# A selective-scan block whose phase 1 gets another order: earlier front steps, whole-group image loads and new roots

## The chip, the cores and the metric

The kernel runs on one core of a Trainium2 chip. The metric is the device time of one execution in microseconds (us). TensorE (PE), VectorE (DVE), ScalarE (ACT), GpSimd (POOL) and SyncE (SP) each take a queue of their own in order and meet at semaphores.

## What is computed

```
h = patches(x) @ W.T + b + pos_emb            # x 64x3x96x96 -> 64 images x 36 patches of 768 -> 192
a = layernorm(h)
delta = softplus(a @ W_dt @ W_dtp + b_dt)     # rank 48
delta = delta * rsqrt(mean(delta**2) + 1e-6) * rms_scale
delta = 5.00005 + 4.99995 * tanh((delta - 5.00005) / 4.99995)
A_bar = (1 + half) / (1 - half)               # half = 0.5 * delta * A, 16 states per channel
B_bar = sqrt(delta) * B_sel / (1 - half)
s[t] = A_bar * s[t-1] + B_bar * 0.5 * (a[t] + a[t-1])    # scan over the 36 patches of an image
h = h + sum_n(C_sel * s[t]) + D_param * a
g = layernorm(h)
h = h + sum of 4 experts of 32 (top 2 of 4 groups, top 2 of 8 in each), 192 -> 768 -> gelu -> 192
```

Everything is float32. An image is 6 rows of 6 patches; a row of patches is a strip.

## The kernel before

Block 1 does all but the experts, block 2 the experts; block 2 is not touched.

**Tiling.** Block 1 takes the strips in Q = 3 groups of two, so that a tile has 128 partitions: 64 images times 2 strips. A tile holds WP = 6 patches side by side (6 x 192 = 1152 numbers a partition). The recurrence of a group has STEPS = 12 patch steps, and each step two halves, so 24 slots (HS) for each group, numbered `k` below.

**The front of a group** makes from the images what the recurrence needs. Its steps carry a slot number `i` in each engine's own function `front(q, i)`. SyncE brings an image piece into one of two buffers of `x_in` (`image`, L192); ScalarE rearranges it into `x_p` (L463). TensorE transposes a patch, 6 transposes in banks MA and MB (`patch`, L605, L617), ScalarE evacuates them to `xt` (L474, L475), TensorE multiplies by the patch weights (`embed`, L620, L624), VectorE adds to `h` (L879), in which GpSimd has put position and bias (L356). These are slots 5 to 10. Then the layer norm: statistics on VectorE, logarithm and exponential on ScalarE for the reciprocal root (L478, L480, slot 12), GpSimd's `centre` (L370), ScalarE's `xn` (L484), the shift matmul (L641, slot 14), transposes (`turn`, L628, slots 15 and 16), the matmul for delta, B and C (`raw`, L672, slots 16 and 17) and their evacuation (L497 to L499). Softplus: exponential and logarithm on ScalarE (L502, L504, slot 17), two sums on GpSimd (L395, L398, slot 18), the last one, `dl`, on VectorE (L911, slot 20). The delta norm on ScalarE: six squares (L508), logarithm and exponential (L511, L513), six tanh (L517, slot 21), then logarithm, `hi`, and square root (L521, L523, L524, slot 22). `lo` and `ub` are GpSimd's (L412, L418). SyncE moves `hi`, `lo` and `ub` to other partitions (`rows_in`, L238). The C columns of the outflow come from 16 matmuls with the banded weights `w_c` (L667, slot 18) and are spread by VectorE.

**A slot of the recurrence.** TensorE makes the inflow of the next half step (`inflow`, L703) from `b_diag`, which GpSimd builds per step (`diagonal`, L367), up to two `log_decay` matmuls (L691) into bank LN, each evacuated by ScalarE's tanh (`decay`, L533), and the outflow of two half steps ago (L723). VectorE does the state (L932, L940) and the output sum (L950). Decays of a pair of steps are made one pair ahead, in slots 0 to 19; the eight of the first pair of a group come in one piece ahead of its loop.

**The order.** In a loop over `q` and `k` each engine's queue has, written by hand, the recurrence's slot of group q, then `back(q - 1, k)` (second layer norm, routing, rank), then `front(q + 1, k)`. On TensorE (`log_decay` starts at L680):

```
for q in range(Q):
    for k in range(HS):
        inflow(n_ + 1)
        patch(q + 1, k - 5)                     # slots 5 to 10
        log_decay(pair, c)
        outflow(n_ - 2)
        log_decay(pair, c + 1)
        back(q - 1, k)
        front(q + 1, k)
        embed(q + 1, k - 5)                     # slots 5 to 10
    for c in range(8):
        log_decay(PAIRS * (q + 1), c)
    inflow(HS * (q + 1))
```

The front of group 0 runs alone, as the set-up. Ahead of it stand the turning of the patch weights and the product of the two delta weights (L594 to L601, evacuated by ScalarE). The back of group 2 runs alone as the tail; TensorE has filler matmuls in it (`warm`, L817, L820), 8, 11 and 5 behind its steps 10, 13 and 23.

## Time and profile before

| | us |
|---|---|
| median of 3 runs | 1098.72 |
| lowest, highest | 1096.55, 1098.8 |
| the profiled execution, its own time | 1108.32 |
| its span, first to last instruction | 1106.3 |
| TensorE busy | 881.3 (80%), mean granted clock 0.879 |
| TensorE weight loads | 738.2 (67%) |
| GpSimd busy | 374.5 (34%) |
| ScalarE busy | 349.5 (32%) |
| VectorE busy | 312.3 (28%) |

Busy times are sums over the whole span, and block 2 takes half of it. A stage has to be read by itself. The granted clock is a share of full speed: 1.00 is 2.4 GHz and 0.50 is 1.2 GHz.

### The profile page before, as it was taken

The numbers are of one execution on the slowest core, as the hardware profiler recorded it, in microseconds if no ns is written. First come the engines' busy times: TensorE is split into PE (matmuls) and PEld (weight loads), VectorE is DVE, ScalarE is ACT, GpSimd is POOL, SyncE is SP. The second block draws the span as 40 slices with busy tenths as digits, with TensorE's granted clock in tenths as the row PEclk, the third lists the DMA queues.
The fourth block names the chain that finished last, engine by engine and source line by source line (L and its number), as shares of the span: only waits on it lengthen the run. The fifth ranks groups of instructions, "written<-read, shape, count | busy, mean of one in ns | idle before, by whom it ended". The sixth has DMA issues, their size and how long they took to land.

```text
span 1106.3 us, 18370 instructions
## 1 busy us (share of the span) xinstructions
PE 881.3 (80%) x5722; PEld 738.2 (67%) x5723; DVE 312.3 (28%) x919; ACT 349.5 (32%) x738; POOL 374.5 (34%) x320
## 2 busy tenths in 40 slices
PE   1561778857679737988778899989999999999994
PEld 1451455533456524655477899889999898898994
DVE  4111425344245527683561000000100000000100
ACT  2255424654435365422142122112222121221220
POOL 6024200522003231100033345344445444444553
PEclk9985689867798768987959999999999999999998
DMA  7301410005000050010602334883524666544324
GB/s 149 97 1 41 106 29 1 1 11 131 6 1 1 7 122 7 1 27 21 197 22 65 58 69 84 223 208 59 127 44 103 145 146 145 124 108 98 46 40 102
DMA packets 61104, 82.19 MB, mean 74 GB/s; under 512 B 8625, under 2 KB 46594, under 8 KB 61026
## 3 DMA queue, kind: packets, MB, share of 16 engines
q1 hardware_dynamic: 43202, 61.51, 20.9%
q0 software_dynamic: 17856, 20.07, 11.1%
q8 instruction: 28, 0.46, 0.2%
q14 instruction: 18, 0.15, 0.0%
HBM read 60.55 MB, written 14.86 MB: 68 GB/s over the span
## 4 chain that ended last, share of the span: by engine, by line
PE 21%; DMA 18%; issue 7%; DVE 3%; ACT 1%; DVEq 0%; POOLq 0%; POOL 0%; ACTq 0%
DMA acc_dram<-ys,ixs 14%; PE ps L1287 9%; PE ps L1280 5%; PE ps L1281 4%; DMA xg<-rows_dram,ixg 4%; PE ps L1258 1%; DVE same_blk L1150 1%; PE ps L1273 1%; DVE is_row L1383 1%; ACT is_blk L1206 1%; PE ps L1247 0%; PE ps L1274 0%; DVE ixs L1409 0%; POOL acc_dram L1178 0%; DVEq L1402 0%
## 5 line engine op out<-in xcount | busy, mean ns | idle before, releaser
L1178 POOL DMA_INDIRECT acc_dram<-ys,ixs x92 | 146.0, 1587 | 245.0 <-DVE ixg L1410 140.7
L1280 PE MATMUL ps<-xa,w1a 128*128 128x128 f32 x1104 | 216.9, 277 | 5.8 <-issue 4.5
L1287 PE MATMUL ps<-w,ht 128*128 128x192 f32 x1104 | 206.0, 338 | 10.7 <-issue 4.9
L1281 PE MATMUL ps<-xb,w1b 65*128 65x128 f32 x1104 | 213.5, 274 | 0.0
L1287 PEld LDWEIGHTS ps<-w,ht 128*128 128x128 f32 x1104 | 184.0, 196 | 20.3 <-issue 19.9
L1236 ACT ACTIVATE ht<-ps 128x768 f32<-128x768 f32 x92 | 74.5, 810 | 385.0 <-PE ps L1281 385.0
L1280 PEld LDWEIGHTS ps<-xa,w1a 128*128 128x128 f32 x1104 | 169.8, 191 | 12.9 <-issue 11.1
L1407 DVE TENSOR_SCALAR ys<-ps,xg 128x192 f32<-128x192 f32 x92 | 38.4, 418 | 461.3 <-PE ps L1287 253.3
L1281 PEld LDWEIGHTS ps<-xb,w1b 65*128 65x128 f32 x1104 | 167.4, 191 | 0.0
L533 ACT ACTIVATE a_t<-ps,cols 128x384 f32<-128x384 f32 x144 | 83.4, 579 | 193.6 <-PE ps L691 191.8
L691 PE MATMUL ps<-l_row,sel 96*128 96x384 f32 x144 | 75.1, 521 | 78.3 <-DMA l_row<-lo 43.1
L691 PEld LDWEIGHTS ps<-l_row,sel 96*128 96x128 f32 x144 | 31.8, 221 | 123.0 <-ACT a_t L533 62.1
L1157 POOL DMA_INDIRECT xg<-rows_dram,ixg x96 | 95.0, 989 | 34.3 <-issue 28.9
L367 POOL TENSOR_TENSOR b_diag<-mask,u_row 128x512 f32<-128x512 f32 x36 | 37.7, 1055 | 164.7 <-PE ps L703 148.4
L703 PE MATMUL ps<-u_row,b_diag 64*128 64x192 f32 x576 | 79.4, 399 | 7.8 <-DVE s_t L940 7.3
L932 DVE TENSOR_TENSOR ps<-ps,s_t 128x384 f32<-128x384 f32 x140 | 71.4, 554 | 44.5 <-PE ps L703 43.9
L940 DVE TENSOR_TENSOR s_t<-ps,a_t 128x384 f32<-128x384 f32 x144 | 72.8, 545 | 29.2 <-PE ps L703 28.7
L703 PEld LDWEIGHTS ps<-u_row,b_diag 64*128 64x128 f32 x576 | 56.4, 220 | 24.7 <-issue 23.3
L723 PE MATMUL ps<-s_t,c_diag 128*32 128x192 f32 x576 | 69.1, 368 | 3.0 <-DVE h L950 2.9
L624 PE MATMUL ps<-w_t,xt 128*128 128x192 f32 x216 | 47.3, 377 | 25.6 <-ACT xt L475 25.6
L624 PEld LDWEIGHTS ps<-w_t,xt 128*128 128x128 f32 x216 | 41.4, 220 | 30.5 <-ACT xt L475 30.5
L723 PEld LDWEIGHTS ps<-s_t,c_diag 128*32 128x32 f32 x576 | 30.6, 118 | 27.4 <-issue 16.5
(233 smaller groups left out, 860.0 us busy)
## 6 DMA issues: line engine op xcount, KB each, us to landing
w<-in_L_ffn_W SPq DMA_DIRECT2D x32, 576.0 KB
w1a<-in_L_ffn_W SPq DMA_DIRECT2D x32, 384.0 KB
x_in<-in_x SPq DMA_DIRECT2D x36, 192.0 KB, 3.5
w1b<-in_L_ffn_W SPq DMA_DIRECT2D x32, 192.0 KB
u_row<-ub SPq DMA_DIRECT2D x18, 156.0 KB, 3.4
rows_dram<-row SPq DMA_DIRECT2D x6, 336.0 KB, 3.7
h<-in_L_tok_pos_emb SPq DMA_DIRECT2D x6, 288.0 KB
l_row<-xt SPq DMA_DIRECT2D x12, 144.0 KB, 3.3
```

The costliest lines, as they stand in the source:

```text
L533: act.activation(a_t[:, pair % 2, :, hh, half, j2 * D:(j2 + 1) * D], ps[:, LN, 0:2 * D].rearrange("p (t d) -> p t d", t=2), ACT.Tanh, scal ...
L624: last = pe.matmul(ps[:, MB, 0:D], xt[:, g % 2, j * 128:(j + 1) * 128], w_t[:, j, :], start=(j == 0), stop=(j == NCH - 1), skip_group_chec ...
L691: pe.matmul(ps[:, LN, 0:2 * D], sel[:, 2 * hh + j2, :], l_row[:, half, slot:slot + 2, :].rearrange("p t d -> p (t d)"), start=True, stop=T ...
L703: last = pe.matmul(ps[:, 2 * hh + half, j2 * D:(j2 + 1) * D], b_diag[r, step % BDR, 8 * (2 * hh + j2):8 * (2 * hh + j2) + 8, :].rearrange( ...
L723: last = pe.matmul(ps[o:o + 32, YB, 0:D], c_diag[:, 2 * tt + half, 2 * hh + j2, :], s_t[:, step % 3, hh, half, j2 * D:(j2 + 1) * D], start ...
L940: dve.tensor_tensor(s_t[:, step % 3, hh, half], parts[half], a_t[:, pair % 2, step % 2, hh, half], ALU.mult).then_inc(s["s"], 1)
L1157: pool.indirect_dma_start(xg[:, j, :], None, rows_dram, bass.IndirectOffsetOnAxis(ixg[:, j:j + 1], 0))\
L1178: pool.indirect_dma_start(acc_dram, bass.IndirectOffsetOnAxis(ixs[:, j:j + 1], 0), ys[:, j, :], None, compute_op=ALU.add).then_inc(s["adde ...
L1236: act.activation(ht[:, j % 2, :].rearrange("p (b m) -> p b m", b=2), ps[:, b:b + 2, 0:MH], ACT.Gelu)\
L1280: pe.matmul(dst, w1a[:, k, c * 128:(c + 1) * 128], xa[:, x, :], start=True, stop=False)
L1281: last = pe.matmul(dst, w1b[:, k, c * 128:(c + 1) * 128], xb[:, x, :], start=False, stop=True)
L1287: last = pe.matmul(ps[:, b, 0:D], ht[:, x, c * BLK:(c + 1) * BLK], w2[:, k, c, :], start=(c == 0), stop=(c == MC - 1))
```

## The change

Block 1 only. In words:

- **Images.** `x_in` has six buffers. The 12 transfers of a group are issued together, those of group 0 right behind the patch weights, those of group q + 2 once group q + 1 is rearranged. Position and bias come behind them on a semaphore of their own (`pos_in`). `x_p` is one patch, and ScalarE rearranges one patch a slot (`split`).
- **Embeddings** stand in slots 1 to 6. In the set-up two sets of banks take turns. In the loops the two decays of a slot stand ahead of the patch evacuation on ScalarE, and the embedding is last of the slot's matmuls on TensorE, ahead of `back` and `front`.
- **Delta weight product**: behind the six embeddings of the set-up (`weights`), evacuated by ScalarE behind the six `xn`.
- **Roots.** All nine reciprocal roots (three fronts, three delta norms, three backs) are a GpSimd `pow` with exponent -0.5 over 128 x 6. ScalarE's logarithms and exponentials for them are gone. Ahead of softplus and ahead of the logarithm of slot 20 ScalarE loads one table that has both functions. The listing of ScalarE's queue has 30 table loads before and 14 after.
- **Front slots**: normalization 12 to 7 and 8, shift 14 to 10, transposes 15 and 16 to 11 and 12, delta matmuls to 12 and 13, softplus 17 to 14, C columns 18 to 15, sums 18 to 16, `dl` 20 to 17, squares 21 to 18, tanh 21 to 19, logarithm, `hi` and square root 22 to 20, `lo` from GpSimd slot 22 to VectorE slot 20, `ub` 22 to 21. Back steps move one to three slots.
- **C columns.** The 16 matmuls of 96 columns with `w_c`, and the 16 copies that built it, are gone. GpSimd multiplies C by a mask (`c_wide`, in the buffer of `x_p`), and 6 matmuls of 16 columns with `sel_r` follow.
- **Decays of the next group's first pair** stand in slots 22 and 23, in banks LN, MA and MB in turn, with two outflows between them; GpSimd's first diagonal of the group is in slot 23.
- The filler matmuls of the tail are gone. `lo`, `combt` and `c_wide` share buffers that exist.

The core of the diff:

```diff
-        w_c = sb("w_c", [128, 2, 8, 128])
+        sel_r = sb("sel_r", [128, 16])
...
-        x_in = sb("x_in", [TP, 2, PATCH * IMG // 2])
-        x_p = sb("x_p", [TP, WP, FLAT])
-        x_flat = x_p[:].rearrange("p g f -> p (g f)")
-
-        def strip(i):
-
-            return x_flat[:, i * WP * D:(i + 1) * WP * D].rearrange("p (g d) -> p g d", g=WP)
-
-        ex, lg, w1, dl = strip(0), strip(1), strip(2), strip(3)
+        x_in = sb("x_in", [TP, NCH, PATCH * IMG // 2])
+        x_p = sb("x_p", [TP, FLAT])
+        c_wide = x_p[:].rearrange("p (g b n) -> p g b n", g=WP, b=8)
+        combt = x_p[0:NE, :].rearrange("p (g n) -> p g n", g=WP)
+        work = sb("work", [TP, 4, WP, D])
+        ex, lg, w1, dl = (work[:, i] for i in range(4))
+        lo = w1
...
+        def banks(q, g):
+
+            if q == 0:
+                return (MA, MB, 2) if g % 2 == 0 else (0, 1, 3)
+            return (MA, MB, MB)
+
+        def decays(q, k):
+
+            pair = PAIRS * q + k // 4 + 1
+            if k < HS - 4:
+                return [(pair, k % 4 * 2), (pair, k % 4 * 2 + 1)]
+            if k >= HS - 2 and q + 1 < Q:
+                return [(pair, 4 * (k - HS + 2) + i) for i in range(4)]
+            return []
+
+        def decay_bank(pair, c):
+
+            return (LN, MA, MB)[c % 3] if pair % PAIRS == 0 else LN
...
-            def image(i):
-
-                q, j = divmod(i, NCH)
-                if i >= 2:
-                    sp.wait_ge(s["x_split"], i - 1)
-                for th in range(2):
-                    sp.dma_start(x_in[64 * th:64 * th + 64, i % 2, :], strips[2 * q + th][j % 2][j // 2]).then_inc(s[f"x_loaded{i % 2}"], 16)
+            def images(q):
+
+                if q > 0:
+                    sp.wait_ge(s["x_split"], WP * q)
+                for j in range(NCH):
+                    for th in range(2):
+                        sp.dma_start(x_in[64 * th:64 * th + 64, j, :], strips[2 * q + th][j % 2][j // 2]).then_inc(s["x_loaded"], 16)
...
-            image(0)
-            image(1)
-            load(b_in[:], t["L0_tok_b"].partition_broadcast(TP))
+            images(0)
...
-            def centre(q, which, r, spread, done, roots):
+            def centre(q, which, r, spread, done):
 
                 pool.wait_ge(s[spread], q + 1)
+                pool.tensor_scalar(rs[:, r], mv[:, which, :, 1], 1e-5, None, ALU.add).then_inc(s[done], 1)
                 pool.tensor_scalar(nb[:, which], mv[:, which, :, 0], -1.0, None, ALU.mult).then_inc(s[done], 1)
-                pool.wait_ge(s[roots], 2 * q + 2)
-                pool.wait_ge(s[done], 2 * q + 1)
+                pool.wait_ge(s[done], 4 * q + 2)
+                pool.tensor_tensor(rs[:, r], rs[:, r], power[:], ALU.pow).then_inc(s[done], 1)
+                pool.wait_ge(s[done], 4 * q + 3)
                 pool.tensor_tensor(nb[:, which], nb[:, which], rs[:, r], ALU.mult).then_inc(s[done], 1)
...
+                if i == 14:
+                    if q == 0:
+                        pool.wait_ge(s["set_dve"], 3)
+                    pool.wait_ge(s["rl"], 3 * (q + 1))
+                    pool.wait_ge(s["patch_t"], WP * (q + 1))
+                    wide = [TP, WP, 8, NST]
+                    pool.tensor_tensor(c_wide, bc[:, :, NST:2 * NST].unsqueeze(2).to_broadcast(wide),
+                                       mask_r[:].unsqueeze(1).unsqueeze(3).to_broadcast(wide), ALU.mult).then_inc(s["c_wide"], 1)
...
+                    pool.wait_ge(s["ss"], q + 1)
+                    pool.tensor_scalar(ss[:], ss[:], HALF * HALF / D, HALF * HALF * 1e-6, ALU.mult, ALU.add).then_inc(s["rsd"], 1)
+                    pool.wait_ge(s["rsd"], 2 * q + 1)
+                    pool.tensor_tensor(rs[:, 1], ss[:], power[:], ALU.pow).then_inc(s["rsd"], 1)
...
+                    if k == HS - 1 and q + 1 < Q:
+                        diagonal(STEPS * (q + 1))
...
+            def split(q, g):
+
+                if g == 0:
+                    act.wait_ge(s["x_loaded"], 32 * NCH * (q + 1))
+                    if q > 0:
+                        act.wait_ge(s["ccol_pe"], q)
+                else:
+                    act.wait_ge(s["patch_t"], q * WP + g)
+                act.activation(x_p[:].rearrange("p (n v) -> p n v", v=PATCH),
+                               x_in[:].rearrange("p j (n w) -> p (j n) w", w=IMG)[:, :, PATCH * g:PATCH * g + PATCH], ACT.Copy).then_inc(s["x_split"], 1)
+
+            def patch_out(q, g):
+
+                act.wait_ge(s["patch_t"], q * WP + g + 1)
+                if q > 0 and g < 2:
+                    act.wait_ge(s["l_in0"], 64 * q)
+                    act.wait_ge(s["l_in1"], 64 * q)
+                if q > 0 or g >= 2:
+                    act.wait_ge(s["emb"], q * WP + g - 1)
+                a, b, _ = banks(q, g)
+                act.activation(xt[:, g % 2, 0:512], ps[:, a, :], ACT.Copy).then_inc(s["patch_c"], 1)
+                act.activation(xt[:, g % 2, 512:FLAT], ps[:, b, 0:256], ACT.Copy).then_inc(s["patch_c"], 1)
...
-                    act.activation(lnv[:, 1], ss[:], ACT.Ln, scale=1.0 / D, bias=cols[:, 2:3]).then_inc(s["rsd"], 1)
-                    act.wait_ge(s["rsd"], 2 * q + 1)
-                    act.activation(rs[:, 1], lnv[:, 1], ACT.Exp, scale=-0.5, bias=cols[:, 5:6]).then_inc(s["rsd"], 1)
+                if i == 19:
...
-                    for kc, p in ((0, 128), (1, 64)):
-                        for b in range(8):
-                            last = pe.matmul(ps[:, MA, 0:96], w_c[0:p, kc, b, :],
-                                             xnt[0:p, kc].rearrange("p g (r b) -> p g r b", b=8)[:, :, :, b],
-                                             start=(kc == 0 and b == 0), stop=(kc == 1 and b == 7), skip_group_check=True)
+                    pe.wait_ge(s["c_wide"], q + 1)
+                    for g in range(WP):
+                        last = pe.matmul(ps[:, MA, 16 * g:16 * g + 16], c_wide[:, g].rearrange("p b n -> p (b n)"), sel_r[:], start=True, stop=True,
+                                         skip_group_check=True)
                     last.then_inc(s["ccol_pe"], 1)
...
+                if pair % PAIRS == 0 and c > 2:
+                    pe.wait_ge(s["a"], n_ - 2)
+                elif n_ >= 1 and (pair % PAIRS > 0 or c == 0):
                     pe.wait_ge(s["a"], n_)
-                pe.matmul(ps[:, LN, 0:2 * D], sel[:, 2 * hh + j2, :], l_row[:, half, slot:slot + 2, :].rearrange("p t d -> p (t d)"),
+                if pair % PAIRS == 0 and c in (1, 2):
+                    pe.wait_ge(s["cc"], q + 1)
+                    pe.wait_ge(s["rl"], 3 * (q + 1))
+                    if q > 1:
+                        pe.wait_ge(s["res"], 3 * (q - 1))
+                pe.matmul(ps[:, decay_bank(pair, c), 0:2 * D], sel[:, 2 * hh + j2, :], l_row[:, half, slot:slot + 2, :].rearrange("p t d -> p (t d)"),
...
-                    if q + 1 < Q and 5 <= k <= 10:
-                        patch(q + 1, k - 5)
-                    pair, c = PAIRS * q + k // 4 + 1, k % 4 * 2
-                    if k < HS - 4:
-                        log_decay(pair, c)
+                    embeds = q + 1 < Q and 1 <= k <= WP
+                    if embeds:
+                        patch(q + 1, k - 1)
+                    todo = decays(q, k)
+                    if todo:
+                        log_decay(*todo[0])
                     if n_ >= 2:
                         outflow(n_ - 2)
-                    if k < HS - 4:
-                        log_decay(pair, c + 1)
+                    for pair, c in todo[1:]:
+                        log_decay(pair, c)
+                    if embeds:
+                        embed(q + 1, k - 1)
                     if q > 0:
                         back(q - 1, k)
                     if q + 1 < Q:
                         front(q + 1, k)
-                        if 5 <= k <= 10:
-                            embed(q + 1, k - 5)
                 if q + 1 < Q:
-                    for c in range(8):
-                        log_decay(PAIRS * (q + 1), c)
```

How instructions move. First ScalarE's queue in loop 0, from the exponential of softplus on (the names: `x_p` holds ex, lg, w1 and dl before, `work` after; `a_t` are decays). Before:

```order
L502 ACTIVATE x_p<-x_p 128x1152
L504 ACT_TABLE_LOAD
L504 ACTIVATE x_p<-x_p 128x1152
L533 ACT_TABLE_LOAD
L533 ACTIVATE a_t<-ps,cols 128x2x192 x4
L508 ACTIVATE x_p,ss<-x_p 128x192 x6
L511 ACT_TABLE_LOAD
L511 ACTIVATE lnv<-ss,cols 128x6
L513 ACT_TABLE_LOAD
L513 ACTIVATE rs<-lnv,cols 128x6
L517 ACTIVATE x_p<-x_p,cols,rs 128x192 x6
L521 ACT_TABLE_LOAD
```

The same stretch after:

```order
L539 ACT_TABLE_LOAD
L540 ACTIVATE work<-work 128x1152
L544 ACTIVATE work<-work 128x1152
L571 ACT_TABLE_LOAD
L571 ACTIVATE a_t<-ps,cols 128x2x192 x8
L548 ACTIVATE work,ss<-work 128x192 x6
L571 ACTIVATE a_t<-ps,cols 128x2x192 x2
L554 ACTIVATE work<-work,cols,rs 128x192 x6
L558 ACT_TABLE_LOAD
```

The logarithm has no load of its own, eight decays in place of four stand between it and the squares, two more between squares and tanh, and the two small steps and their loads are gone.

Second, TensorE's queue at the end of loop 0, from the inflow of slot 22 on. Before, with what each row waits for:

```order
L703 MATMUL ps<-u_row,b_diag 128x192 [waits s,bd]
L703 MATMUL ps<-u_row,b_diag 128x192 x3
L723 MATMUL ps<-s_t,c_diag 32x192 [waits ye,s]
L723 MATMUL ps<-s_t,c_diag 32x192 x3
L723 MATMUL ps<-s_t,c_diag 32x192 [waits s]
L723 MATMUL ps<-s_t,c_diag 32x192 x3
L691 MATMUL ps<-l_row,sel 128x384 [waits a,l_in0]
L691 MATMUL ps<-l_row,sel 128x384 [waits a] x7
L703 MATMUL ps<-u_row,b_diag 128x192 [waits s,bd]
```

After:

```order
L769 MATMUL ps<-u_row,b_diag 128x192 [waits s,bd]
L769 MATMUL ps<-u_row,b_diag 128x192 x3
L757 MATMUL ps<-l_row,sel 128x384 [waits a,l_in0]
L789 MATMUL ps<-s_t,c_diag 32x192 [waits ye,s]
L789 MATMUL ps<-s_t,c_diag 32x192 x3
L757 MATMUL ps<-l_row,sel 128x384 [waits rl,cc] x2
L757 MATMUL ps<-l_row,sel 128x384 [waits a] x2
L789 MATMUL ps<-s_t,c_diag 32x192 [waits s]
L789 MATMUL ps<-s_t,c_diag 32x192 x3
L757 MATMUL ps<-l_row,sel 128x384 [waits a] x3
L769 MATMUL ps<-u_row,b_diag 128x192 [waits s,bd]
```

The first decay stands ahead of the last two outflows; before, all eight stood behind them, each behind the tanh of the one before.

Third, TensorE in the set-up. Before:

```order
L589 MATMUL ps<-ident,a_t 128x96 x12
L594 MATMUL ps<-ident,wdt 48x128
L595 MATMUL ps<-ident,wdt 48x64
L597 MATMUL ps<-ident,a_pad 96x96 x2
L600 MATMUL ps<-wdtp,wdt_t 128x192
L601 MATMUL ps<-wdtp,wdt_t 64x192
L617 MATMUL ps<-ident,x_p 128x128 x6
L624 MATMUL ps<-w_t,xt 128x192 x6
```

After:

```order
L633 MATMUL ps<-ident,a_t 128x96 x12
L670 MATMUL ps<-ident,x_p 128x128 x12
L682 MATMUL ps<-w_t,xt 128x192 x6
L670 MATMUL ps<-ident,x_p 128x128 x6
L682 MATMUL ps<-w_t,xt 128x192 x6
...
L682 MATMUL ps<-w_t,xt 128x192 x12
L640 MATMUL ps<-ident,wdt 48x128
L641 MATMUL ps<-ident,wdt 48x64
L643 MATMUL ps<-ident,a_pad 96x96 x2
L647 MATMUL ps<-wdtp,wdt_t 128x192
L648 MATMUL ps<-wdtp,wdt_t 64x192
L701 MATMUL ps<-xn,to_high 128x192
```

The product of the delta weights stood ahead of the first patch and now stands between the last embedding and the shift, and each patch's transposes go ahead of the embedding of the one before.

## Rows read from the trace of the kernel before

**Rows 1.** Windows by stage: start:end, length, busy time of five engines, granted clock, DMA share, GB/s

```profile
0.00:117.78 117.78, 47.47 (x208) 37.34 (x210) 25.53 (x56) 45.44 (x89) 44.05 (x62) 0.83 0.35 79
117.78:262.40 144.62, 106.50 (x605) 73.91 (x606) 57.20 (x134) 66.40 (x123) 33.58 (x23) 0.76 0.14 34
262.40:420.00 157.60, 112.80 (x675) 80.36 (x675) 72.37 (x181) 74.07 (x141) 33.98 (x25) 0.79 0.14 35
420.00:502.20 82.20, 72.08 (x496) 43.63 (x495) 64.76 (x157) 32.64 (x60) 9.90 (x11) 0.89 0.06 16
502.20:538.40 36.20, 30.74 (x109) 19.39 (x109) 12.55 (x42) 7.57 (x19) 0.43 (x2) 0.84 0.15 38
538.40:1106.30 567.90, 511.70 (x3635) 483.61 (x3635) 79.93 (x350) 123.40 (x307) 252.56 (x197) 0.94 0.46 105
```

**Rows 2.** Windows of the set-up: first transfers, delta weight product, eight first decays

```profile
3.00:15.00 12.00, 2.18 (x12) 1.89 (x12) 3.78 (x3) 1.93 (x6) 9.48 (x30) 1.00 1.04 245
20.59:24.45 3.86, 3.28 (x10) 1.72 (x10) 3.86 (x5) 0.86 (x4) 3.76 (x2) 1.00 0.00 0
107.67:117.78 10.11, 5.41 (x8) 2.28 (x9) 0.00 (x0) 4.06 (x7) 3.08 (x3) 0.50 0.82 180
```

**Rows 3.** Timeline of the set-up: start, length, engine, line, operation, idle before it

```profile
20.69 7.77 POOL L356 TENSOR_TENSOR h<-h,b_in 128x1152 f32<-128x1152 f32 x3 [4.59 <-DMA b<-in_L_ffn_b]
...
36.60 1.51 PE L617 MATMUL ps<-ident,x_p 128*128 128x128 f32 x6 [12.73 <-ACT x_p L463]
...
44.86 2.22 PE L624 MATMUL ps<-w_t,xt 128*128 128x192 f32 x12 [0.96 <-ACT xt L475]
46.91 1.05 PE L617 MATMUL ps<-ident,x_p 128*128 128x128 f32 x6
...
63.38 0.36 DVE L879 TENSOR_TENSOR h<-ps,h 128x192 f32<-128x192 f32 x1 [3.44 <-PE ps L624]
...
66.74 0.21 POOL L376 TENSOR_TENSOR nb<-nb,rs 128x6 f32<-128x6 f32 x1 [1.57 <-ACT rs L480]
...
69.77 1.01 PE L641 MATMUL ps<-xn,to_high 128*128 128x192 f32 x2 [6.43 <-ACT xn L484]
```

**Rows 4.** Windows of single slots: first embedding (loops 0, 1), another embedding, plain, softplus

```profile
135.31:146.88 11.57, 8.61 (x37) 6.29 (x36) 1.82 (x5) 4.07 (x7) 0.00 (x0) 0.62 0.31 83
277.77:294.48 16.71, 8.96 (x36) 6.63 (x37) 2.06 (x5) 9.06 (x16) 1.21 (x2) 0.61 0.00 0
294.48:301.43 6.95, 5.52 (x37) 4.24 (x37) 2.48 (x6) 1.92 (x4) 1.06 (x1) 0.95 0.02 4
184.90:187.27 2.37, 2.37 (x18) 1.37 (x19) 2.37 (x10) 1.16 (x2) 0.00 (x0) 1.00 0.01 3
211.56:225.22 13.66, 9.17 (x50) 8.12 (x49) 0.76 (x1) 6.92 (x9) 5.44 (x3) 0.69 0.01 1
```

**Rows 5.** Timeline of loop 0: ScalarE's roots, and TensorE in the softplus slot

```profile
187.97 1.28 ACT L478 ACT_TABLE_LOAD   x1
189.27 0.30 ACT L478 ACTIVATE lnv<-mv,cols 128x6 f32<-128x6 f32 x1
...
218.12 0.69 PE L691 MATMUL ps<-l_row,sel 96*128 96x384 f32 x1 [4.49 <-ACT a_t L533]
218.61 7.00 PE L667 MATMUL ps<-xnt,w_c 128*128 128x96 f32 x31
```

**Rows 6.** Windows from `dl` to the first decay of loop 1, and of its eight decays

```profile
231.67:250.86 19.19, 5.59 (x49) 3.32 (x45) 7.83 (x16) 14.32 (x27) 7.81 (x3) 0.68 0.14 31
250.86:262.40 11.54, 6.84 (x16) 3.71 (x18) 0.00 (x0) 4.64 (x8) 3.08 (x3) 0.50 0.72 157
```

**Rows 7.** Timeline: `dl` and `lo` at the end of loop 0, the count in the tail

```profile
231.67 1.35 DVE L911 TENSOR_TENSOR x_p<-x_p 128x1152 f32<-128x1152 f32 x1
...
245.12 2.61 POOL L412 TENSOR_TENSOR lo<-x_p,xt 128x1152 fp32r<-128x1152 f32 x1 [9.39 <-ACT xt L523]
...
528.12 0.26 PE L754 MATMUL ps<-mask,tri 128*128 128x224 bf16 x1
```

More of the change, by code:

```diff
@@ L84, in tower @@
         mask8 = sb("mask8", [128, 8])
+        power = sb("power", [128, WP])
+        mask_r = sb("mask_r", [128, 8])
         is_low = sb("is_low", [96, 1])
@@ L230, in _ @@
             sp.dma_start(acc_dram[TOK:TOK + BLK, :], zero[:, 0:D]).then_inc(s["pad_set"], 16)
-            for i in range(2, NCH + 2):
-                image(i)
+            images(1)
             sp.wait_ge(s["a_in"], 2)
@@ L280, in results @@
                     sp.dma_start(by_strip(acc_dram, q, th), hb(q)[64 * th:64 * th + 64]).then_inc(s["stored"], 16)
+            rows_in(0, 0)
+            rows_in(0, 1)
             for q in range(Q):
-                rows_in(q, 0)
-                rows_in(q, 1)
                 if q + 1 < Q:
-                    for i in range(2, NCH + (2 if q + 2 < Q else 0)):
-                        image(NCH * (q + 1) + i)
                     next_row(q)
+                    if q + 2 < Q:
+                        images(q + 2)
+                    rows_in(q + 1, 0)
+                    rows_in(q + 1, 1)
                 if q > 0:
@@ L431, in _ @@
                         front(q + 1, k)
-            back(Q - 1, 4)
+            back(Q - 1, 5)
         @block.scalar
@@ L566, in _ @@
                 for k in range(HS):
-                    pair, c = PAIRS * q + k // 4 + 1, k % 4 * 2
-                    if k < HS - 4:
+                    for pair, c in decays(q, k):
                         decay(pair, c)
-                        decay(pair, c + 1)
+                    if q + 1 < Q and 1 <= k <= WP:
+                        patch_out(q + 1, k - 1)
                     if q > 0:
@@ L760, in back @@
                     last.then_inc(s["cnt_pe"], 1)
-                    weights(0)
-                if i == 22:
+                    weights_turn(0)
+                if i == 19:
                     pe.wait_ge(s["rk"], 2 * q + 2)
-                    weights(1)
-                if i == 23:
-                    for f in range(3):
+                    weights_turn(1)
+                if i in (20, 21):
+                    for f in ((0, 1) if i == 20 else (2,)):
                         if f == 2:
@@ L780, in weights @@
                 last.then_inc(s["comb_t"], 1)
+            patch(0, 0)
+            for g in range(WP):
+                if g + 1 < WP:
+                    patch(0, g + 1)
+                embed(0, g)
+            weights()
             for i in range(HS):
-                if 5 <= i <= 10:
-                    patch(0, i - 5)
-                    embed(0, i - 5)
                 front(0, i)
@@ L815, in _ @@
             outflow(HS * Q - 1)
-            def warm(count):
-                for _ in range(count):
-                    pe.matmul(ps[:, 0, 0:384], ident[:], w_t[:, 0:2, :].rearrange("p j d -> p (j d)"), start=True, stop=True, skip_group_check=True)
-            idle = {10: 8, 13: 11, 23: 5}
             for i in range(HS):
                 back(Q - 1, i)
-                warm(idle.get(i, 0))
         @block.vector
@@ L1027, in routing @@
                     link(dve.tensor_tensor(split(mask[:, 0:WP, :]), pick[:, :, 1:GE, :], chosen, ALU.mult))
-            for i in range(HS):
-                if 5 <= i <= 10:
-                    embedded(0, i - 5)
+            for g in range(WP):
+                embedded(0, g)
+                front(0, g + 2)
+            a_rows_in()
+            for i in range(8, HS):
                 front(0, i)
```

318 lines of the change are left out of this document (157 added, 161 removed).

## The prediction

> **What bounds the kernel now.** I read the busy time by stages first [rows 1]. The program has two blocks. The second, with the experts, takes 567.9 us and no line of it is touched. The first takes 538.4 us: a set-up of 117.8, two recurrence loops of 144.6 and 157.6 in which the front of the next strip group is threaded through 24 slots, a third loop of 82.2 without a front, and a tail of 36.2. In the two long loops TensorE is busy for 106.5 and 112.8 us at a mean granted clock of 0.76 and 0.79 of full speed, and no other engine for half the time. So no engine is the bound there: order is. Each engine takes its queue in order, and one late step holds all 24 slots.
>
> Four kinds of holding show. In the set-up, the first patch transposes start only at 36.60, released by a ScalarE rearrangement that waited for image transfers [rows 3]. In the loops a plain slot (two decays, inflow, outflow) takes 2.37 us and one with an embedding 6.95 [rows 4]; but the first embedding slot takes 11.57 in loop 0 and 16.71 in loop 1, and the slot of the softplus 13.66 [rows 4]. Inside that one TensorE waits 4.49 us for a decay of ScalarE, and then does 7.00 us of matmuls with `w_c` [rows 5]. Last, 19.19 us pass from the softplus sum to the first decay of the next loop, and 11.54 more for eight decays that alternate with ScalarE in one bank [rows 6].
>
> **The set-up.** All 12 image transfers are now issued ahead of everything else but the patch weights. A third of the images is 2.36 MB (64 x 3 x 96 x 96 numbers of 4 bytes, over 3) and the weights are 0.59 MB (192 x 768 numbers); at the 245 GB/s that the queue moved from 3 to 15 us, 2.95 MB take 12 us, so the images are there at about 15 [rows 2]. The position rows and the bias (1.87 MB, each of 36 rows written to 64 partitions) come behind them, at about 23, and GpSimd's addition, 7.77/3 = 2.6 us, ends near 25.6 [rows 3]; until then the third embedding waits. Today six embeddings take from 36.60 to 63.38, 4.5 us each with their waits; two sets of banks in turn leave their transposes and matmuls, 1.05 + 2.22 = 3.3 us [rows 3], my estimate. First h at about 25.8, the last at about 37.4, against 63.38 [rows 3]: -26.0. Then three edits. The root of the variance leaves ScalarE: before, two table loads and two small steps (2 x (1.28 + 0.30), some 3.1 us in a loop; [rows 5]); now four small GpSimd steps, such as the one of 0.21 [rows 3]: -1.1, as the first load was hidden here. The product of the two delta weights, a chain of 3.86 us that used to lie in front of the images [rows 2], now stands behind the six normalizations, of which about 2.9 are uncovered: +2.9. So the shift matmul, today at 69.77 [rows 3], comes near 45.6: -24.2. From there the chain has the same steps; `lo` goes from GpSimd (2.61 us) to VectorE (1.35 for such a size) [rows 7], less a little for the second power: -1.0. The eight decays use three banks, so they are paced by a cold matmul of 0.69 us [rows 5] and not by matmul plus tanh: 10.11 [rows 2] to 5.6, -4.5. **Set-up: -30.**
>
> **The two long loops.**
> - Softplus slot: the 16 matmuls of 96 columns become 6 of 16 columns behind a GpSimd multiply of 768 elements, which at 2.61 us for 1152 [rows 7] is 1.7 and lies beside ScalarE's table loads of 1.28 us each, its exp and its log. The 4.49 us wait stays. 7.00 us become at most 6/16 of that, 2.6, and at least about 0.6; I take 1.5. With what cold clock goes along, about -5 each: **-10.**
> - Layer norm roots off ScalarE: three times 3.1 us (one front in each loop, one back in loop 1): **-9.**
> - Embedding slots: six of 6.95 plus 3 us for a cold first one. Loop 0: 11.57 less 6.95 less part of the cold, -3, and four slots ahead of it that carried image rearrangements, -3. In loop 1 16.71 less 9.95 is 6.8, of which 3.1 were counted: -3.7, and -2. The rearrangement of the next patch (one, into a single buffer) sits behind the patch evacuation, beside an embedding of 2.2 us. **-12.**
> - The end of the chain: the sum `dl` moves from slot 20 to slot 17, so three more slots lie beside the chain: -8. Two of four loads and two small steps leave it (-3.2), `lo` gives -1.3, the decays -3.6 of 11.54 (TensorE now does two outflows between them). Against this, the squares stand behind the decays of slot 18 on ScalarE and the tanh behind those of slot 19 (+5), VectorE waits at slot 20 for `hi`, with the states of slots 21 to 23 behind it (+1), and in loop 1 two evacuations of routing weights come in between (+2 once). -9 a loop: **-18.**
>
> The third loop loses one root, -3; the tail -1. Leaving out the filler matmuls of the tail is set at nothing: what they hold up now (the count starts at 528.12, [rows 7]) and what a colder clock costs the last short matmuls are each near 1 us. GpSimd's power is in no row. The nearest is 0.21 [rows 3]; I take 0.5 and allow 3, nine times, for the range. The sum is -30 - 49 - 4 = -83, rounded to -84 since cold stretches shrink with the waits. Against the profiled span of 1106.3 (its run 1108.3) that is about 1022 (1024); against the median of 1098.7, **1015**.
>
> One rule bears on the size. In this trace a table load is a row of 1.28 us and the next activation starts 0.02 behind it, with no hole ahead of it [rows 5]. The listing has 30 loads before and 14 after, and I priced each at 1.3. The Trainium skill ("ScalarE: Activation LUTs", What ACT_TABLE_LOAD costs) adds a drain of about 1.38 us to each switch; by it the sum would be some 20 us larger. The rows disagree with it.
>
> **Rivals.**
> 1. The chain merely moves. In the loops the delta chain is bound by ScalarE's queue whatever slot it starts in: squares, tanh, log, exp and 48 decays share it, and ScalarE is busy for 66 of 144.6 us only, which speaks against. If the three slots and half of the embedding gain do not come, the loops give 27 in place of 49: 1037 to 1045. Chance 0.17.
> 2. The clock comes along. The loops ran at 0.76 and 0.79, plain slots at 1.00, the eight decays at 0.50. Were TensorE fed well enough to stay at 2.4 GHz rather than 1.2, about a tenth of its 219 busy microseconds goes too: 985 to 995. Against it: the waits for ScalarE stay. 0.15.
> 3. Each table switch costs more than its row. If it were double, 2.6 us, 16 fewer give 21 us more: 994. The 0.02 us gaps speak against it. 0.02. The skill's page named above is the one that says so.
> 4. Slower than before: the power on GpSimd. All nine (three fronts, three delta norms, three backs) lie on or near the path, and nothing else can run while the normalization waits. At t us each the time is 1015 + 9(t - 0.5); it passes 1098.7 at t = 9.8 us. For it: no row shows this operation, and it stands on the slowest elementwise engine. Against: six elements a partition, where another operation takes 0.21 [rows 3]. 0.04, time 1110.
> 5. The images do not come sooner: if 12 transfers at once land at 25 us rather than 15, the set-up loses 8 and the time is 1023, inside my range; 0.02 of their own.
>
> **Numbers.** My forecast has 0.60 (999 to 1032), the rest as above. The range 994 to 1040 holds it, rival 5, two thirds of rival 2, and half of rival 1, about 0.8; an allowance of 2 us for each power lies in it too. A difference of 0.2%, 2.2 us, is what this kernel's measurements can tell from none (its three runs lie 2.3 apart). Only rival 4 is not faster: faster 0.95, the same 0.01, slower 0.04.
>
> **What the profile after would show.** Images loaded by about 15 us and last h near 37; shift matmul near 46; first inflow near 88 and not 117.8. Loops of 118 and 132 us, a third of 79, a tail of 35, the second block unchanged at 568 within 3. Softplus slot near 9 us; from the first decay of the new loop to its second inflow 8 us. GpSimd's power row under 1 us. I am wrong if the loops stay above 130 and 145, if a power takes more than 3 us, or if the second block moves by more than 5.

## The result and the profile after

The changed kernel took 1036.84 us (median of 3 runs, 1023.83 to 1037.15) against 1098.72: ratio 0.9404, 95% interval 0.9292 to 0.9517. Measured again in six runs beside eleven of the kernel before, it took 1029.47 us (1024.71 to 1034.78) against 1101.86: ratio 0.9332, interval 0.9291 to 0.9373. The change gives 62 to 72 us. The forecast, 1015 us, was a gain of 84 us and so too large; its range, 994 to 1040, holds both medians. One of the six runs of the kernel with its roots back on ScalarE, 1054.9 us, fell in a slower state and is left out below.

The profiled execution has a span of 1035.4 us, where the prediction had about 1022. Its stages, in windows with the columns of [rows 1] and cut at the same events:

```profile
0.00:90.82 90.82, 39.91 (x188) 34.22 (x189) 18.74 (x39) 41.14 (x84) 45.04 (x66) 0.77 0.51 112
90.82:211.18 120.36, 95.60 (x584) 67.02 (x586) 58.69 (x135) 59.17 (x114) 37.64 (x29) 0.84 0.19 46
211.18:345.54 134.36, 108.56 (x655) 75.22 (x655) 76.95 (x182) 64.23 (x129) 38.00 (x31) 0.83 0.09 19
345.54:424.86 79.32, 68.49 (x495) 42.75 (x493) 65.36 (x157) 28.29 (x55) 11.69 (x13) 0.93 0.12 34
424.86:463.50 38.64, 16.40 (x61) 12.98 (x62) 12.55 (x41) 5.87 (x16) 2.04 (x4) 0.54 0.13 34
463.50:1035.40 571.90, 515.71 (x3635) 488.76 (x3635) 79.99 (x350) 123.45 (x307) 251.81 (x197) 0.93 0.46 105
```

| stage, us | before | after | difference | forecast of it | after, second profile |
|---|---|---|---|---|---|
| set-up | 117.8 | 90.8 | -27.0 | -30 | 90.4 |
| loop 0 | 144.6 | 120.4 | -24.3 | -49 for both loops | 119.5 |
| loop 1 | 157.6 | 134.4 | -23.2 | | 130.5 |
| third loop | 82.2 | 79.3 | -2.9 | -3 | 81.3 |
| tail | 36.2 | 38.6 | +2.4 | -1 | 38.6 |
| block 2 | 567.9 | 571.9 | +4.0 | 0 | 567.2 |

The two loops together gave 47.5 us against the 49 of the prediction's sum. (Its list of stages at the end, with loops of 118 and 132 us, adds up to 52, so it does not agree with its own sum; the sum made the forecast.) Block 1 is 75 us shorter, where the sum had 83. Of the 8 us that are missing, 3.4 are the tail's and 3.0 the set-up's. Block 2, in which no instruction differs, took 559.4 to 571.9 us in the fourteen profiles of this study. A single span is not to be read closer than that, and the stages of block 1 are what tells experiments apart. They move as well: loop 1 of the same kernel took 134.4 and 130.5 us, the third loop 79.3 and 81.3.

The timeline of the set-up after, to be held against [rows 3]:

```profile
16.02 0.84 ACT L492 ACTIVATE x_p<-x_in 128x768 f32<-128x768 f32 x1 [7.68 <-DMA x_in<-in_x]
...
24.16 7.84 POOL L373 TENSOR_TENSOR h<-h,b_in 128x1152 f32<-128x1152 f32 x3 [7.88 <-DMA h<-in_L_tok_pos_emb]
...
37.36 0.36 DVE L932 TENSOR_TENSOR h<-ps,h 128x192 f32<-128x192 f32 x1 [1.20 <-PE ps L682]
...
39.92 1.36 POOL L394 TENSOR_TENSOR rs<-rs,power 128x6 f32<-128x6 f32 x1
...
47.07 1.01 PE L701 MATMUL ps<-xn,to_high 128*128 128x192 f32 x2 [0.63 <-ACT w_all L513]
...
71.53 1.34 POOL L443 TENSOR_TENSOR rs<-ss,power 128x6 f32<-128x6 f32 x1
72.95 1.28 ACT L554 ACT_TABLE_LOAD   x1 [2.27 <-POOL rs L443]
74.24 2.73 ACT L554 ACTIVATE work<-work,cols,rs 128x192 f32<-128x192 f32 x6
...
85.49 3.90 PE L757 MATMUL ps<-l_row,sel 96*128 96x384 f32 x8 [23.43 <-DMA l_row<-work]
...
90.82 2.61 PE L769 MATMUL ps<-u_row,b_diag 64*128 64x192 f32 x14 [1.43 <-POOL b_diag L385]
```

The images are there at 16, the last h stands at 37.7, the eight decays take 5.3 us and not 10.1. Two rows differ from the forecast: a power over six elements a partition takes 1.33 to 1.36 us where 0.5 was taken, and here the table that tanh needs is loaded only behind the wait for the power (72.95, after 2.27 us of idle time).

Windows of slots in the changed kernel: a plain embedding slot, the first one of loop 0, the first one of loop 1, the softplus slot (slot 15 now, with the matmuls of the C columns), and from `dl` to the first decay of the next group.

```profile
113.08:119.71 6.63, 5.20 (x37) 3.91 (x36) 2.83 (x7) 2.65 (x5) 0.00 (x0) 1.00 0.00 0
95.66:106.03 10.37, 8.27 (x29) 6.59 (x28) 1.19 (x4) 3.96 (x7) 0.00 (x0) 0.50 0.02 4
214.17:223.10 8.93, 6.95 (x38) 5.45 (x37) 3.53 (x10) 3.96 (x7) 0.00 (x0) 0.81 0.01 3
168.86:178.15 9.29, 5.05 (x31) 4.14 (x30) 3.71 (x8) 6.63 (x7) 6.48 (x4) 0.84 0.01 2
181.71:203.04 21.33, 12.65 (x98) 7.62 (x96) 12.89 (x25) 14.89 (x30) 6.82 (x4) 0.90 0.13 28
```

The softplus slot fell from 13.66 to 9.29 ([rows 4]; forecast 9). From `dl` to the first decay it takes 21.33 us instead of 19.19, but six slots lie beside it instead of three.

### The profile page after: what moved, and what is told of

It is laid out like the page before. It is cut to its first block, busy times and chain, and to the rows that moved or that the text cites. A ratio compares the mean times of both kernels' runs of the same rounds, so it can differ in the third digit from the quotient of the medians.

```text
span 1035.4 us, 18159 instructions
## 1 busy us (share of the span) xinstructions
PE 844.7 (82%) x5614; PEld 721.0 (70%) x5615; DVE 312.3 (30%) x904; ACT 322.2 (31%) x704; POOL 386.2 (37%) x339
## 4 chain that ended last, share of the span: by engine, by line
PE 25%; DMA 17%; issue 8%; DVE 3%; ACT 1%; DVEq 1%; POOL 0%; POOLq 0%; ACTq 0%
DMA acc_dram<-ys,ixs 12%; PE ps L1346 11%; PE ps L1339 6%; DMA xg<-rows_dram,ixg 5%; PE ps L1340 5%; DVE same_blk L1209 1%; PE ps L1317 1%; PE ps L1332 1%; DVE is_row L1442 1%; ACT is_blk L1265 1%; PE ps L1333 1%; PE ps L1306 0%; DVE ixs L1468 0%; POOL acc_dram L1237 0%; DVEq L1461 0%
## 5 line engine op out<-in xcount | busy, mean ns | idle before, releaser
L1346 PE MATMUL ps<-w,ht 128*128 128x192 f32 x1104 | 210.1, 343 | 10.1 <-issue 5.2
L1346 PEld LDWEIGHTS ps<-w,ht 128*128 128x128 f32 x1104 | 188.7, 200 | 18.1 <-issue 17.7
L757 PE MATMUL ps<-l_row,sel 96*128 96x384 f32 x144 | 69.0, 499 | 40.7 <-DMA l_row<-work 23.4
```

The costliest lines, as they stand in the source:

```text
L757: pe.matmul(ps[:, decay_bank(pair, c), 0:2 * D], sel[:, 2 * hh + j2, :], l_row[:, half, slot:slot + 2, :].rearrange("p t d -> p (t d)"), s ...
L1346: last = pe.matmul(ps[:, b, 0:D], ht[:, x, c * BLK:(c + 1) * BLK], w2[:, k, c, :], start=(c == 0), stop=(c == MC - 1))
```

## The experiments

Every kernel was timed in six runs or more, beside the kernel before on the same chip. The median of the kernel before differs between these groups of runs, from 1099.76 to 1102.76 us. So each difference is given twice: of the medians, and of the ratios to the kernel before, in us. The changed kernel has the ratio 0.9332 (0.9291 to 0.9373).

**The changed kernel again**, with no edit.

> The changed kernel itself, to see how far its runs lie apart and where. Its three runs were 1023.8, 1036.8 and 1037.2 us, and the profiled span has 463.5 us in block 1 and 571.9 in block 2, against 538.4 and 567.9 before. Theory: block 1 repeats within 2 us, and the 13 us between runs lie in block 2 and its granted clock; ratio to before 0.935 to 0.945. Rival: they lie in block 1 (a wait that goes one way or the other in the loops), then block 1 of this profile differs from 463.5 by more than 5 us whenever the time does.

1029.47 us, and runs 10 us apart (13 us in the first three). Block 1 was 460.4 us (463.5 in the first profile), block 2 567.2 (571.9). The difference lies in both, so neither view holds alone. A single run of this kernel tells nothing below 10 us.

**The fillers of the tail back.**

```diff
...
+            idle = {7: 8, 10: 11, 21: 5}
             for i in range(HS):
                 back(Q - 1, i)
+                warm(idle.get(i, 0))
```

> The changed kernel with the filler matmuls of the tail put back (8, 11 and 5, behind back steps 7, 10 and 21). Theory: without them the tail runs at a granted clock of 0.59 instead of 0.84 and grew from 36.2 to 38.6 us, and block 2 starts cold; with them the tail is 35 to 36 us and block 2 about 2 us shorter, in all 3 to 6 us faster than the changed kernel. Rival (the prediction's): what the fillers hold up and what the clock costs cancel, difference within 2 us.

1028.15 us, ratio 0.9315 (0.9277 to 0.9353). Its tail in the window view, then its logits (the routing matmuls of `back`), then the logits of the changed kernel:

```profile
427.02:460.00 32.98, 29.16 (x109) 17.75 (x109) 12.57 (x41) 5.76 (x16) 2.05 (x4) 0.89 0.15 39
```

```profile
437.24 4.27 PE L813 MATMUL ps<-wrt,xnt 128*128 128x36 f32 x24 [0.73 <-ACT xnt L481]
```

```profile
435.99 6.91 PE L813 MATMUL ps<-wrt,xnt 128*128 128x36 f32 x24 [0.73 <-ACT xnt L481]
```

The tail is 5.7 us shorter, 33.0 for 38.6, at a granted clock of 0.89 for 0.54; 2.6 of it are the logits. Block 2 did not get shorter (567.8). The time shows 1.3 us of it (1.9 by the ratios), within the uncertainty. That the fillers are worth something in the tail is shown; that it reaches the time is not.

**All nine roots back on ScalarE** (one line and one step of the edit):

```diff
-                pool.tensor_tensor(rs[:, r], rs[:, r], power[:], ALU.pow).then_inc(s[done], 1)
...
+                if i == 7:
+                    act.wait_ge(s["ag"], q + 1)
+                    act.activation(lnv[:, 0], mv[:, 0, :, 1], ACT.Ln, bias=cols[:, 1:2]).then_inc(s["rs"], 1)
+                    act.wait_ge(s["rs"], 2 * q + 1)
+                    act.activation(rs[:, 0], lnv[:, 0], ACT.Exp, scale=-0.5).then_inc(s["rs"], 1)
...
```

> The changed kernel with all nine reciprocal roots back on ScalarE as logarithm and exponential. Prediction's view: the roots' move gained 1.1 in the set-up, 9 us in the loops, 3 in the third loop and 1 in the tail, and two loads a delta norm; undone, 14 to 20 us slower. Rival: the power took 1.36 us and not 0.5, it puts a tanh load behind its wait in the set-up, and the tail's normalization came no earlier than before, so undoing costs only what the table loads among the decays cost, 4 to 9 us.

1045.73 us, ratio 0.9465 (0.9419 to 0.9511): 16.3 us slower by the medians and 14.7 by the ratios, in the lower half of the prediction's band of 14 to 20. By stage, against the two profiles of the changed kernel, loop 0 got 6.6 to 7.4 us longer, loop 1 4 to 8 and the third 4 to 6. The set-up, however, got 3.2 to 3.6 us shorter, against the prediction's sign. Its timeline there:

```profile
68.60 0.30 ACT L551 ACTIVATE lnv<-ss,cols 128x6 f32<-128x6 f32 x1
68.94 0.30 ACT L553 ACTIVATE rs<-lnv,cols 128x6 f32<-128x6 f32 x1
69.31 1.28 ACT L558 ACT_TABLE_LOAD   x1
```

The last square ends at 68.57 and tanh has its table at 70.6, 2.0 us later; with the power those are 70.67 and 74.24, 3.6 us. From the statistics to the first `xn` it is 2.2 us with ScalarE and 2.9 with the power. The rest of the 3.2 is the last h, which stood 0.7 to 1.2 us earlier.

This kernel has 30 table loads, 16 more than the changed one. At 1.28 us a row they are 20.5 us, and the time moved by 15 to 16. In its trace a load starts at most 0.08 us behind the row before it, and work that is ready starts 0.01 us behind the load. The Trainium skill ("ScalarE: Activation LUTs", What ACT_TABLE_LOAD costs) adds a drain of about 1.38 us to each switch; with it 16 loads would be 42.6 us, an estimate. These rows have no such hole. The time disagrees too, but more weakly, since not every load lies on the path.

**One bank for the eight first decays.**

```diff
-            return (LN, MA, MB)[c % 3] if pair % PAIRS == 0 else LN
+            return LN
...
```

> The changed kernel with the eight first decays of every group in bank LN alone, each behind the tanh of the one before. Prediction's view: 4.5 us in the set-up and up to 3 us at the end of each of the two loops, 8 to 11 us slower in all. Rival: in the loops the first inflow of the next group waits for the transfer of the u rows and its diagonal anyway (done at 208.1 us, the inflow starts at 209.7), so only the set-up and a part of the loops' decays count, 4 to 7 us.

1042.81 us, ratio 0.9450 (0.9413 to 0.9486): 13.3 us slower (13.0 by the ratios), more than the 8 to 11 that were expected. The eight decays of its set-up, and those of the changed kernel:

```profile
85.20:95.31 10.11, 5.41 (x9) 2.27 (x9) 0.00 (x0) 4.07 (x7) 3.08 (x3) 0.50 0.83 180
```

```profile
85.49:90.82 5.33, 3.87 (x8) 2.23 (x8) 0.00 (x0) 3.88 (x8) 1.10 (x2) 0.50 0.95 212
```

The eight decays of the set-up took 4.8 us more. At the end of both loops slots 22 and 23 together, from the start of one inflow to the start of the next, went from 8.28 to 13.09, 4.8 each: 14.4. The prediction priced 4.5 + 2 x 3.6 = 11.7.

**The chain one slot later, and one slot earlier** (all front steps from 14 on, on four engines):

```diff
-                if i == 14:
+                if i == 15:
...
```

> The changed kernel with every front step from the softplus on (slots 14 to 21) one slot later on all engines. Prediction's view: a slot of the chain laid beside the recurrence is worth 8/3 us a loop, so 4 to 6 us slower over two loops. Rival (the chain merely moves): ScalarE's queue sets its end whatever the slot, difference within 1.5 us.

> The same steps one slot earlier (13 to 20). If slots are worth what the prediction took, 4 to 6 us faster; if the waits at the old places only move (the softplus now stands in one slot with the last two delta matmuls and their evacuations), within 1.5 us.

Later: 1030.65 us, ratio 0.9365 (0.9317 to 0.9413), slower by 1.2 us (3.6 by the ratios). Earlier: 1033.52, ratio 0.9377 (0.9325 to 0.9428), slower by 4.1 (5.0). Neither is clear of noise. In the profiles both directions made the two loops together longer: 259.6 us with the later chain and 257.9 with the earlier one, against 254.7 and 250.1 in the two profiles of the changed kernel. So the later chain does not refute the price of 4 to 6 us, and the earlier one did not bring it. In the earlier one the time from the start of `dl` to the first decay of the next group grew from 21.33 us to 24.0 in loop 0 and to 30.4 in loop 1: there the chain only stretched. The slots show why no sum over slots works: with the later chain slot 21 of loop 0 fell from 9.18 to 1.86, and slots 22 and 23 together rose from 8.28 to 18.19.

**The squares one slot earlier on ScalarE.**

```diff
-                if i == 18:
+                if i == 17:
                     act.wait_ge(s["dl"], q + 1)
```

> The changed kernel with the six squares of ScalarE one slot earlier (17), so behind four and not six of the decays that follow the softplus. In the profile dl was there at 183.06 and the squares began at 187.58, behind those decays, which the prediction priced at +5 a loop. Theory: 2.4 us a loop come back, 4 to 5 us faster. Rival: the decays of slot 18, then late by 2.1 us, hold TensorE instead and nothing is gained, within 1 us.

1026.90 us, ratio 0.9325 (0.9276 to 0.9373): 2.6 us faster (0.8 by the ratios), not clear of noise. Slot 21 of loop 0 went from 9.18 to 8.07. In loop 1 it stayed at 7.4. `dl` and the tanh of the delta norm in loop 0, in the changed kernel and then in this one:

```profile
181.71 1.35 DVE L965 TENSOR_TENSOR work<-work 128x1152 f32<-128x1152 f32 x1
191.55 2.74 ACT L554 ACTIVATE work<-work,cols,rs 128x192 f32<-128x192 f32 x6 [0.22 <-POOL rs L443]
```

```profile
179.25 1.35 DVE L965 TENSOR_TENSOR work<-work 128x1152 f32<-128x1152 f32 x1
189.50 2.72 ACT L554 ACTIVATE work<-work,cols,rs 128x192 f32<-128x192 f32 x6
```

The squares began 2.9 us behind `dl` and not 4.5, but the tanh came 8.9 us behind it and not 8.5. It now stood behind the decays of slot 19, which the edit left where they were. So moving the squares alone is worth nothing that was measured. The prediction's +5 for squares and tanh together is not tested by it.

**The patch evacuation ahead of the decays on ScalarE.** Both kernels have the decays first; the change names that order and keeps it.

```diff
-                    for pair, c in decays(q, k):
-                        decay(pair, c)
                     if q + 1 < Q and 1 <= k <= WP:
                         patch_out(q + 1, k - 1)
+                    for pair, c in decays(q, k):
+                        decay(pair, c)
```

> The changed kernel with the patch evacuation ahead of the two decays of its slot on ScalarE, in slots 1 to 6 of both loops. In the profile TensorE stands 1.43 us ahead of every embedding for the evacuation, which waits behind the second decay. Theory: the evacuation then lies beside the decay and the outflow, and an embedding slot loses about 1 us, 8 to 14 us faster over twelve slots. Rival (the order of the change is the better one): the decays come 1 us later, TensorE waits for them ahead of the second decay matmul, and VectorE's states too; 0 to 10 us slower.

1014.78 us, ratio 0.9216 (0.9168 to 0.9265): 14.7 us faster by the medians and 12.8 by the ratios, clear of noise. In the second profile of the changed kernel ScalarE evacuates behind the second decay, and TensorE waits ahead of the embedding:

```profile
230.28 0.58 ACT L571 ACTIVATE a_t<-ps,cols 128x384 f32<-128x384 f32 x1 [0.56 <-PE ps L757]
230.76 0.59 ACT L504 ACTIVATE xt<-ps 128x512 f32<-128x512 f32 x1
231.24 0.39 ACT L505 ACTIVATE xt<-ps 128x256 f32<-128x256 f32 x1
```

```profile
229.81 0.44 PE L757 MATMUL ps<-l_row,sel 96*128 96x384 f32 x1
231.68 1.57 PE L682 MATMUL ps<-w_t,xt 128*128 128x192 f32 x8 [1.43 <-ACT xt L505]
```

With the evacuation first:

```profile
110.79 0.60 ACT L504 ACTIVATE xt<-ps 128x512 f32<-128x512 f32 x1 [2.29 <-PE ps L670]
111.29 0.38 ACT L505 ACTIVATE xt<-ps 128x256 f32<-128x256 f32 x1
111.55 0.58 ACT L571 ACTIVATE a_t<-ps,cols 128x384 f32<-128x384 f32 x1
112.66 0.58 ACT L571 ACTIVATE a_t<-ps,cols 128x384 f32<-128x384 f32 x1 [0.53 <-PE ps L757]
```

```profile
110.86 0.84 PE L789 MATMUL ps<-s_t,c_diag 128*32 128x192 f32 x8
112.19 0.44 PE L757 MATMUL ps<-l_row,sel 96*128 96x384 f32 x1 [0.48 <-ACT a_t L571]
112.47 2.11 PE L682 MATMUL ps<-w_t,xt 128*128 128x192 f32 x12
```

The evacuation, 0.9 us, now lies beside the decay and the outflow. TensorE waits 0.48 ahead of the second decay and not at all ahead of the embedding. Ten of the twelve slots went from 6.63 us to 5.48, 11.5 us; against the second profile the first of loops 0 and 1 gave 1.9 and 1.1 more. The two loops together got 10.5 us shorter than in that profile and 15.1 than in the first, since three later slots of loop 0 took 4.4 us more than in the second.

**The C columns alone, in the kernel before.**

```diff
...
+                    pool.tensor_tensor(c_wide[:], bc[:, :, NST:2 * NST].unsqueeze(2).to_broadcast(wide),
+                                       mask_r[:].unsqueeze(1).unsqueeze(3).to_broadcast(wide), ALU.mult).then_inc(s["c_wide"], 1)
...
-                            last = pe.matmul(ps[:, MA, 0:96], w_c[0:p, kc, b, :],
...
+                        last = pe.matmul(ps[:, MA, 16 * g:16 * g + 16], c_wide[:, g].rearrange("p b n -> p (b n)"), sel_r[:], start=True, stop=True,
...
```

> One part of the change alone, in the kernel before: the C columns by a GpSimd multiply and 6 matmuls of 16 columns in place of the 16 matmuls with w_c. Prediction's view: 5 us in each of the two softplus slots, 10 us faster than before in all. Rival: the slot is held by the decays behind exponential and logarithm, and the multiply comes between GpSimd's sums of the chain, 2 to 5 us faster only.

1102.12 us against 1102.76, ratio 0.9996 (0.9968 to 1.0024): nothing, and the interval does not reach the 10 us of the prediction. Yet the slot gave most of what was forecast, in both loops. The softplus slot, then the third loop of this kernel:

```profile
206.23:215.78 9.55, 5.05 (x31) 4.14 (x30) 1.17 (x1) 6.93 (x9) 8.17 (x5) 0.79 0.00 0
410.70:502.78 92.08, 82.41 (x503) 49.41 (x503) 65.65 (x157) 33.27 (x61) 10.00 (x11) 0.78 0.06 15
```

And the third loop of the kernel before, the same instructions:

```profile
418.59:502.20 83.61, 73.49 (x503) 45.04 (x503) 64.76 (x157) 33.22 (x61) 9.90 (x11) 0.89 0.06 16
```

The slot gave 4.1 us twice. By stage loop 0 got 9.4 us shorter, but loop 1 1.8 us longer. The third loop, with the same 503 matmul records, ran at a granted clock of 0.78 for 0.89 and took 8.5 us more. That a lower clock took the gain back is how this one profile reads. The twelve runs agree with it in the sum; they do not show in which stage it was lost, and no run shows why the clock differed there.

**The images of group 0 behind all constants.**

```diff
-            images(0)
...
             assert n[0] == NCONST, n
+            images(0)
```

> The changed kernel with the 12 image transfers of group 0 behind position, bias and all constants in SyncE's queue. Prediction's view: the images then come at some 26 to 28 us and not at 16, the first patch transposes 10 to 12 us later, the last h and the first inflow too, less the 7 us in which the third embedding waits for GpSimd's position sums today: 5 to 9 us slower. Rival: the set-up's gain came from the alternating banks and the moved weight product, within 2 us.

1034.19 us, ratio 0.9367 (0.9331 to 0.9403). ScalarE got the images at 27.0 us and not at 15.3, the last h was 10.2 us later and the first inflow 11.2. The time is 4.7 us higher (3.9 by the ratios), just below the 5 to 9 that were expected, and the two intervals overlap. In this profile loop 0 was 2.4 us and block 2 5.4 us shorter than in the second profile, which a single profile cannot separate from chance. So the images' 11 us are shown in the set-up; what they are worth in time is not.

**Three and four edits together**: the evacuation first, the squares in slot 17, the fillers back; and with the two roots of the set-up on ScalarE as well.

> The changed kernel with patch evacuations ahead of the decays, the squares one slot earlier and the filler matmuls back. patch_first gave 14.7 us against the changed kernel of its neighbour job, the squares 2.6 in time and 0.5 to 1 in block 1, the fillers 5.7 in the tail's profile and 1.3 in time. If they add: 1007 to 1012 us, ratio to before near 0.918; if the fillers give nothing outside the profile, as patch_first (0.9216).

> three_edits with the two roots of the set-up (group 0) back on ScalarE. In scalar_roots the set-up was 87.2 us and in the changed kernel 90.4 to 90.8, while both loops and the third were longer; theory: the power loses where ScalarE has nothing else to do, so the set-up gets 3 us shorter and nothing else changes. Rival: the 3 us were a transfer that came earlier, set-up as in three_edits.

1011.24 us, ratio 0.9146 (0.9100 to 0.9191), and 1009.47 us, ratio 0.9140 (0.9099 to 0.9181). Both beat the changed kernel, by 18 and 20 us (20 and 21 by the ratios), within what was expected if the three edits add. The fourth edit gave 2.5 us in the set-up (87.0 for 89.5) and 1.8 in time (0.7 by the ratios), which is not separable. The windows of the first two stages of the four edits:

```profile
0.00:87.04 87.04, 38.69 (x188) 32.92 (x189) 18.79 (x42) 44.83 (x90) 41.88 (x62) 0.77 0.53 116
87.04:194.63 107.59, 88.27 (x585) 61.66 (x586) 58.66 (x135) 59.09 (x114) 37.63 (x29) 0.90 0.23 52
```

## Why the prediction came out as it did

- **What bounds the kernel: right.** Order and not an engine. TensorE's busy time fell by 37 us in the profile (881.3 to 844.7) and the span by 71, and the evacuation's place alone, with the same instructions, is worth 13 to 15 us.
- **Set-up, -30: measured -27.0.** Images at 15 (16.0), last h at 37.4 (37.7) and decays in 5.6 (5.3) hold. The shift matmul came at 47.07 and not at 45.6. From the shift to the first decay the forecast was 1 us less than before; it was 0.5 us more (38.4 for 37.9), the power and the tanh load behind it.
- **Softplus slots, -10: measured -8.7**, 4.4 each. The six cold matmuls took 2.6 us, at the upper bound, the multiply 1.5 for 1.7. But alone in the kernel before this slot gain was worth nothing in time.
- **Roots, -9 in the loops, -3 and -1 behind them, -1.1 in the set-up: the sum held roughly, the parts did not.** Undone, with the delta norms' loads and small steps that the chain counts, they cost 15 to 16 us of the 14 to 20. All of that came from the three loops, where ScalarE's two loads stand among decays. In the set-up the sign was wrong: the root's move costs 2.3 us there (0.8 at the normalization, 1.5 at the delta norm). In the tail it gave nothing. The step that missed is the price of the power, 0.5 us for 1.35; if all nine lie on the path, as the prediction took, that is 7.7 us.
- **Embedding slots, -12: not isolated.** The first ones went from 11.57 to 10.37 us (the forecast had -3) and from 16.71 to 8.93 (the forecast had -6.8 with the root). The prediction took the later slots at their old 6.95 and put no price on the order inside them. That was the largest single thing found: 13 to 15 us, and it speaks against decays ahead of the evacuation. This is no error in the sum, as 6.63 was measured, but a wait that was in the trace of before too and was not looked at.
- **End of the chain, -18: the length held, the worth of a slot stays open.** The decays were priced somewhat low (13.3 us undone, for 11.7 with the set-up's). From the start of `dl` to the first decay the prediction's terms (19.19 - 3.2 - 1.3 + 5 + 1) make 20.7 us, and 21.33 were measured; the squares stood 4.5 us behind `dl`. So "+5" is a delay that the trace has. "Three more slots beside the chain, -8" was not isolated: one slot later cost 1 to 4 us, which does not exclude 8/3 us a loop, and one slot earlier gained nothing. With both the loops' total came out within 1.5 us of the sum.
- **Tail, -1, and the fillers at nothing: wrong.** The tail grew by 2.4 us, and the fillers are worth 5.7 in it; with them it would have been 3.2 us shorter than before. The step that failed is "what a colder clock costs the last short matmuls is near 1 us": the logits alone took 6.91 us for 4.27, and the stage ran at 0.54.
- **The remaining difference between forecast and median.** The gain forecast for block 1 was 8 to 9 us too large in the first profile. Another 4 are block 2, in which nothing changed and which swings by 12 us between profiles. The other 9 of the 22 us come from the start of the sum: its terms are read from a profiled run of 1108.3 us and taken off a median of 1098.7. That part is chance, and with it the first median missed the forecast's own 999 to 1032 and only the range held it.
- **What is shown of the gain.** Undone one at a time, the roots cost 15 to 16 us and the banks of the first decays 13, both clear of noise; the images cost 4 to 5, which is not, and the C columns alone gave nothing. No run takes back the slots of the embeddings, the two sets of banks in the set-up or the weight product. Their share of the 62 to 72 us is read from stages alone.
- **Rivals.** "The chain merely moves" gave the loops 27 us; they gave 47.5, so it is out as a whole, though its band of 1037 to 1045 begins at the first median. What it says of a slot's worth is seen with the chain one slot earlier. The clock did come along in the loops, 0.76 and 0.79 to 0.84 and 0.83, but by a part only, and the tail's fell from 0.84 to 0.54. TensorE's busy time in the loops fell by 15 us where that rival has 22, and 8.8 of the 15 are the C columns' matmuls (7.00 to 2.58 us, twice). The images came at 16 us and not at 25. The slower case, powers at 9.8 us, is out: 1.36 is the largest of nine. The dearer table switch is out as well, by the rows.

## What to carry to other kernels

When a stage is bound by order, look first at what each engine waits for inside the slot that repeats most: a wait of 1.4 us in a slot that occurs twelve times was worth 13 to 15 us. The roots, moved off ScalarE, gained in the loops, where its queue holds decays, and lost 2.3 us in the set-up, where it had nothing else to do. A gain read from one slot should be tested alone: the C columns gave 4.1 us in each of two slots and nothing in time. And where an unchanged part swings by 12 us, the stages tell more than the span, though a stage of the loops swings by up to 4 us itself.
